# Placing and sending a block's rows five slots later in the third gated stage of a two-layer transformer kernel

## What was changed

With nf = 8 alone, pick moves one slot later (offsets 7 and 8 for 6 and 7), count from 8 to 13 and place from 9 to 14, which is one period later, j = 5 and 6. The last block has its own offsets, count 9 and place 10. Place of block k now waits until the logits of block k + 1 are done, and the logits no longer wait for the placing of the block ahead. Sending follows place, as before. The one step counter `rstep` becomes two, `pick_step` and `place_step`. With nf = 16 the offsets stay.

```diff
@@ choose_step
-        step, four = S["rstep"], blk(i, BT)
-        if k > 0 or i > 0:
-            dve.wait_ge(step, CHOOSE * i + k)
+        four = blk(i, BT)
+        if k < COUNT_AT:
+            step = S["pick_step"]
+            wait_past(dve, step, COUNT_AT * i + k)
+        else:
+            step = S["place_step"]
+            wait_past(dve, step, PLACES * i + k - COUNT_AT)
@@ send_rows
-        pool.wait_ge(S["rstep"], CHOOSE * i + CHOOSE - 1)
+        pool.wait_ge(S["place_step"], PLACES * i + PLACES - 1)
@@ sorted_ffn
-        PICK, COUNT, PLACE, SEND = [6] * 6 + [7] * 5, 8, [9] * 8, 9
-        PERIODS = NB + 1 + SEND // nf
+        LATE = nf < NF0
+        if LATE:
+            PICK, COUNT, PLACE, LAST_COUNT, LAST_PLACE = [7] * 6 + [8] * 5, 13, 14, 9, 10
+        else:
+            PICK, COUNT, PLACE, LAST_COUNT, LAST_PLACE = [6] * 6 + [7] * 5, 8, 9, 8, 9
+        PERIODS = NB + 1 + LAST_PLACE // nf
...
+        def last_apart(i, j, place, last):
+
+            return ([k for k in blocks_at(i, j, place) if k < NB - 1] +
+                    [k for k in blocks_at(i, j, last) if k == NB - 1])
@@ logits_of
-                if k >= 1:
-                    pe.wait_ge(S["rstep"], CHOOSE * (k - 1) + COUNT_AT + 3)
+                if k >= 1 and not LATE:
+                    pe.wait_ge(S["place_step"], PLACES * (k - 1) + 3)
@@ count
-                pe.wait_ge(S["rstep"], CHOOSE * k + COUNT_AT)
+                pe.wait_ge(S["pick_step"], COUNT_AT * (k + 1))
@@ tensor, per slot
-                    for k in blocks_at(i, j, COUNT):
+                    for k in last_apart(i, j, COUNT, LAST_COUNT):
                         count(k)
@@ vector, per slot
-                    for n in range(COUNT_AT, CHOOSE):
-                        for k in blocks_at(i, j, PLACE[n - COUNT_AT]):
+                    for k in last_apart(i, j, PLACE, LAST_PLACE):
+                        if LATE and k + 1 < NB:
+                            dve.wait_ge(S["logit_done"], k + 2)
+                        for n in range(COUNT_AT, CHOOSE):
                             choose_step(dve, k, n, S, bank(B_R))
```

More of the change, by code:

```diff
@@ L651, in build @@
     CHOOSE, COUNT_AT = 19, 11
+    PLACES = CHOOSE - COUNT_AT
     RAW_AT = 2 * P
@@ L766, in count_all @@
     def count_all(pe, S):
-        pe.wait_ge(S["rstep"], CHOOSE * NB)
+        pe.wait_ge(S["place_step"], PLACES * NB)
         for k, m in ((2, before), (3, onesb)):
@@ L780, in then @@
             dve.wait_ge(S["end_step"], n)
-        dve.wait_ge(S["rstep"], CHOOSE * NB)
+        dve.wait_ge(S["place_step"], PLACES * NB)
         then(dve.scalar_tensor_tensor(blocks, iota[:, 0:E1], -float(REGION), taken[:], ALU.mult, ALU.add))
@@ L1146, in sorted_ffn @@
         names = ("up_done", "g_done", "g_copied", "hid_done", "dn_done", "oT_ready", "back_done", "added", "step", "root", "scaled",
-                 "xT_done", "xT_copied", "logit_done", "r_init", "rstep", "counted", "filled", "tagged", "spaced", "all_counted",
+                 "xT_done", "xT_copied", "logit_done", "r_init", "pick_step", "place_step", "counted", "filled", "tagged", "spaced", "all_counted",
                  "end_step", "logits_scaled", "pos_step", "listed", "sorted", "exp_done")
```

## The computation

```python
x = x + _L1_attn_ref(_layernorm(x, axis=-1), P_q, P_k, P_v, P_o)
x = x + 0.5 * _L1_ffn_ref(_layernorm(x, axis=-1), Wg, W1, b1, W2, b2)

# _L1_attn_ref
    V = jnp.einsum('bmd,hdv->bhmv', x, P_v)
    o = jnp.einsum('bhmm,bhmv->bhmv', key_weights, V)
    y = jnp.einsum('bhmv,hdv->bmd', o, P_o)

# _L1_ffn_ref
    logits = xt @ Wg
    gates = jax.nn.softmax(logits, axis=-1)
    idx1, idx2 = ...   # the best and the second of 8 experts
    p1 = jnp.cumsum(mask1, axis=0) - mask1          # how many tokens before this one chose its expert
    xe = xe.at[idx1, pos1].add(xt * keep1[:, None]) # rows placed by expert
    xe = xe.at[idx2, pos2].add(xt * keep2[:, None])
```

## Where the time went without the edit

| what | value |
|---|---|
| time, median of 3 (range) | 1857.72 us (1857.51 to 1860.91) |
| profiled execution: its own time, its span | 1857.95 us, 1856.1 us |
| PE busy | 1495.1 us, 81% |
| DVE busy | 1382.3 us, 74% |
| ACT busy | 1037.7 us, 56% |
| POOL busy | 821.4 us, 44% |
| granted TensorE clock, mean | 0.919 |

### Its profile

The page is one execution under the profiler, slowest core; times in us unless marked ns, Lnnn a source line. Parts: engine busy times, 40 slices in busy tenths (PEclk is TensorE's granted clock), DMA queues, the critical chain, the costliest instruction groups (busy, mean ns, idle before and its releaser), DMA issues. The chain is left out here.

```text
span 1856.1 us, 29994 instructions
## 1 busy us (share of the span) xinstructions
PE 1495.1 (81%) x7885; PEld 1079.4 (58%) x7885; DVE 1382.3 (74%) x3975; ACT 1037.7 (56%) x2169; POOL 821.4 (44%) x717
## 2 busy tenths in 40 slices
PE   2799997989769999779962778887888779949991
PEld 1577775757546666467751556655666546637771
DVE  7678884537865656767777699999999967757776
ACT  2477772212141111368853699999999832238881
POOL 4166652000041233326672666566666504536673
PEclk9899997979769999889995899999999989969996
DMA  4499101000030000222213994000000000122225
GB/s 99 63 168 169 18 1 23 1 0 1 0 92 7 16 24 20 67 57 72 68 30 91 174 166 80 1 1 1 1 1 1 1 0 30 36 56 60 68 60 142
DMA packets 181872, 91.38 MB, mean 49 GB/s; under 512 B 43797, under 2 KB 176614, under 8 KB 181760
## 3 DMA queue, kind: packets, MB, share of 16 engines
q1 hardware_dynamic: 167552, 71.05, 21.0%
q0 software_dynamic: 9984, 16.89, 2.8%
q10 hardware_dynamic: 4224, 2.10, 0.4%
HBM read 32.46 MB, written 61.18 MB: 50 GB/s over the span
## 5 line engine op out<-in xcount | busy, mean ns | idle before, releaser
L2410 DVE CUSTOM_DVE_ANT_0 psum<-psum,cmask 128x128 f32<-128x128 f32 (+7 forms) x512 | 375.3, 785 | 27.2 <-PE psum L2317 26.3
L2380 ACT ACTIVATE psum<-psum,gate 128x128 f32<-128x128 f32 (+7 forms) x512 | 366.8, 719 | 40.2 <-DVE gate L2410 32.6
L2064 POOL DMA_INDIRECT answers<-ed,answer_to x184 | 195.1, 1060 | 53.4 <-issue 52.4
L1190 PE MATMUL psum<-raw_all,w 128*128 128x512 f32 x384 | 196.3, 594 | 0.0
L494 PE MATMUL psum<-xl,wreg 128*128 128x512 f32 (+1 forms) x320 | 185.5, 580 | 3.0 <-PEq L90 2.1
L1128 POOL TENSOR_TENSOR hl<-hg,hh 128x512 fp32r<-128x512 f32 x96 | 124.2, 1295 | 120.5 <-ACT hh L1044 112.4
L173 POOL TENSOR_TENSOR spare_p<-spare_p 128x1 f32<-128x1 f32 x62 | 23.4, 378 | 347.9 <-DVE row_no L727 234.8
L1296 DVE SCALAR_TENSOR_TENSOR raw_all<-psum,hg 128x512 f32<-128x512 f32 x128 | 88.0, 691 | 80.5 <-PE psum L496 80.5
L495 PE MATMUL psum<-xh,wreg 128*128 128x512 f32 (+1 forms) x320 | 127.7, 399 | 0.0
L496 PE MATMUL psum<-xh,wreg 128*128 128x512 f32 (+1 forms) x320 | 127.5, 398 | 0.0
L2317 PE MATMUL psum<-gT 64*128 64x384 f32 (+3 forms) x768 | 93.1, 374 | 42.4 <-ACT psum L2380 42.4
(11 more groups left out here) (369 smaller groups left out, 4074.1 us busy)
## 6 DMA issues: line engine op xcount, KB each, us to landing
rows<-blank SPq DMA_DIRECT2D x146, 258.0 KB, 7.0
row<-rows SPq DMA_DIRECT2D x46, 256.0 KB, 2.9
raw_all<-answers SPq DMA_DIRECT2D x32, 256.0 KB, 4.1
raw_all<-in_L_ffn_W_dram SPq DMA_DIRECT2D x16, 256.0 KB, 3.3
answers<-ed,answer_to POOLq DMA_INDIRECT x184
x<-in_L_attn_x_dram SPq DMA_DIRECT2D x4, 512.0 KB, 6.1
out_dram<-x ACTq DMA_DIRECT2D x8, 256.0 KB
rawD<-in_L_ffn_values_dram SPq DMA_DIRECT2D x4, 256.0 KB
```

The lines of the kernel that those rows point to most:

```text
L1190: pe.matmul(bank(B_OUT[i % 2]), col(dn, j), hidden[:, n % HID, :], start=(j == 0), stop=(j == nf - 1)).then_inc(S["dn_done"], 1)
L2064: pool.indirect_dma_start(answers, bass.IndirectOffsetOnAxis(ap=answer_to[:, out.odd, t:t + 1], axis=0), y_row[:, out.odd, t, :], None, bo ...
L2380: return act.activation(src, src, ACT.Exp, bias=kept_at(arg, u, q, a), scale=-1.0, accum_out=kept_at(esum, u, q, a))
L2410: return dve.tensor_tensor_reduce(src, src, mask, 1.0, 3e38, ALU.add, ALU.min, kept_at(arg, u, q, a))
```

## Forecast, written ahead of the run

TensorE was taken to set the middle's pace, 15.0 us a period, and the last block's eight sends the end. The loop's lag and the 11.7 us later end summed to about +15.5 us: 1873 us, range 1865 to 1878.

## Timing with the edit

The edit cost 0.80% of the run time.

The changed kernel takes 1872.23 us (median of 9 runs, 1867.79 to 1879.38) against 1857.81 us (median of 10, 1855.85 to 1860.91). The ratio is 1.0080, with a 95% interval of 1.0065 to 1.0095: slower by 14.4 us. The profiled execution took 1873.73 us, its span is 1871.9 us.

A forecast was written before the change was run, and what follows sets the result against it.

The forecast's parts named there:

- The loop of tag, place and send: Stage's middle: block k + 2's tag awaits block k's landing, with block k + 1's place behind it; 15.8 us against 15.0.
- The lag over five turns: Middle periods: the loop, longer than a period, puts the sends some 4 us behind, less 0.3 from TensorE.
- The end: Stage's end: block 5's landing delays block 6's placing, and block 7 starts sending at 1651.4 against 1639.73, 11.7 us later.
- TensorE's gain: TensorE, stage's middle: freed of the wait before the count's weights, 0.3 us a period, at most 2 us in all.
- The rival: Sends land sooner, tag never waits, TensorE keeps 2 us; block 6's late sends add 6 us; no separate chance given.

## Afterwards

### Why the prediction was right, and which of its terms were off

The forecast was 1873 us, in a range of 1865 to 1878, as a sum of three terms: TensorE freed of a wait for the count, a loop through the row buffers that slows each period, and a longer end of the stage. Measured was 1872.23 us, 14.4 us slower. **The main cause is that GpSimd's eight sends of the last block start 15.9 us later, and two things of like weight make them late. Placing a block now stands, in VectorE's program, behind a tag (a write into a row buffer) that waits for the sends of that buffer to land, which are themselves late. And blocks 5 and 6 of 0 to 7 are placed so late that three blocks' sends queue at the end of the stage.** With only the tag moved one slot on, to where it stands behind the placing, all else as changed, the kernel took 1865.61 us: 6.6 us less, with 7.7 us left. Taken apart by the first send of the last block, the waiting tags made 9.5 of the 15.9 us and the late placing 6.4. The medians give them the other order, so the runs don't tell which is the larger. The profile of the changed kernel agrees: six tags waited 18.4 us for landing sends, where none waited before.

First sends are counted here from the start of block 2's logits on TensorE in the same execution.

- *The loop of tag, place and send* was forecast at 15.8 us a turn against a period of 15.0. Measured turns, from first send to first send of the next block, were 15.5, 15.8, 15.4, 17.1 and 15.4 us. The undisturbed turn is 15.4: 11.2 from first send to landing, 1.6 from tag to place's scan, 2.6 to the first send. The forecast turn was 0.4 us too long. In the timeline the gating and the scan each start 0.08 us before the instruction ahead of them ends, so summed durations counted 0.16 us twice; the landing was taken at 2.43 us and was 2.3 in that turn; and 0.1 us was an allowance for wakes.
- *The lag over five turns* was forecast at about 4 us. Against the kernel with the tag out of the way block 5 began sending 4.9 us later (69.0 against 64.1). The size was near in part by luck: the steady part is 15.4 against 14.9 us a turn, 2.6 us over five turns and not 4. Another 1.7 came from one slow landing, of block 3. Its last send began at 1607.29 and the tag could run at 1611.30, 4.0 us later, where the last block's landed in 2.4. Some 0.4 came from the landing of block 1, which took 2.7.
- *The end* was forecast as landing of block 5, tag and norm, place of block 6, then 10.2 us until block 7. The chain of work that ended last has these steps in this order. From block 5's first send to block 6's it was 14.8 us (forecast 15.1), and from there to block 7's 10.2 (forecast 10.2).
- *TensorE's gain* was mis-sized. Forecast was 0.3 us a period, read from 0.68 us that the weight load of the count sat idle. In the run with the tag behind the placing three periods of TensorE took 44.66 us against 45.00 before, so 0.11 us each. The 0.68 us were idle time of the weight load alone: the timeline shows no idle time of TensorE's matmuls there (their ends are modelled). With the tag ahead of the placing TensorE lost instead: its down products waited 3.6 us in all, six times, for late gatings, a wait that was not there before.
- *The rival*, in which the tag waits for nothing and only block 6's late sends count, was priced at 6 us. The changed kernel's tags did wait, but the price was well read: with the tag moved the kernel was 7.7 us slower than before, and with block 6 alone late 6.0 us. The tag's wait came on top. The rival's last step, that a kernel which hid the end as well would come near 1856 us, did not show: with the tag moved and blocks 5 to 7 placed early it took 1858.91 us.

The Trainium skill, page "DMA: Bandwidth & Descriptors", section "Anatomy of one DMA — SWDGE (gpsimd) path", puts most of a DMA's fixed 2.0 us on the receipt of the write in the target memory, ahead of the semaphore. The trace agrees in size, with 2.42 us from the start of the last send to its landing. How that splits no run here shows. The loop was made of 8.9 us of issuing eight small sends and only 2.3 to 2.4 of this latency.

The 6.4 us of late placing by itself have a plain reason: block 5 is placed near the end of the last period with up products, and three blocks' sends at 10.2 us each must then go out, all on the path. With the tag moved and blocks 5 to 7 placed early this fell to 2.2 us by first sends, and the time, 1858.91 us, could not be told from the kernel before. The step counter split in two, with the old offsets, took 1858.80 us and is no part of it.

### What to carry to other kernels

When a step is moved later in a software pipeline, list who waits for what it frees, and look whether one of those waits stands ahead of the step itself in the same engine's program. If so the buffer's whole round trip becomes a loop, and its length (starts subtracted from starts) has to fit in a period. A stage that hands over through a queue also wants that queue nearly empty at its end. In the middle periods GpSimd sat idle for 4.5 us ahead of each block's sends, and late placing alone cost nothing that could be measured there; at the end one late block held back the block behind it, and the last sends began 5.4 us later.

### What the runs showed of the hardware that had not been expected

One landing of eight indirect sends took 4.0 us from the start of the last of them, where the median is 2.3. In the kernel before such a delay has slack to go into: a middle block's last send began at 1580.32 and the next tag of that buffer ran at 1591.18, 10.9 us later, without waiting. Here it went into the loop in full, and one turn was 17.1 us and not 15.4. The first 8 us of the stage also showed a mean granted TensorE clock of 0.79 in the profiled execution after, so a part of them at the lower of its two levels (1.2 and 2.4 GHz), and 1.00 in the 16 us behind; before, it was 1.00 through the first 24 us. That is why the sends are counted from block 2's logits above. The runs do not say what made the slow landing or the lower clock.
